# Two local-attention layers as one pipeline of 16 tiles, with the feed-forward part inside the slots

## What was changed

Both layers run as one loop of 22 slots over 16 tiles. The feed-forward part goes by pairs of tiles: pair p is shifted in slot 2p+5, normalised and sent through the first product and GELU in slot 2p+6, and through the output product and the update in slot 2p+7. Its buffers in PSUM are those of the attention, between their other uses. The weights of both layers have buffers of their own and are loaded at the start; the scaled rotary table of the second layer is made in slot 2. The causal input of the first sequence is made in slots 18 to 21. The clearing of the stacks is gone: the causal score products read only the rows that hold data. All reads of the stacks are issued in the layers' block. The diff, cut to its core:

```diff
-    def clear(self, pool, n):
-
-        stack, half = (self.QS + self.KS)[n], P // 2
-        pool.memset(stack[half:P, :, :].rearrange("p h s -> p (h s)").bitcast(F32), 0.0).then_inc(self.cleared.sem, 1)
-        pool.wait_ge(self.cleared.sem, self.cleared.at(n))
...
                 env["load_attention"](sp, 0)
+                env["load_ffn"](sp, 0)
+                env["load_attention"](sp, 1)
+                env["load_ffn"](sp, 1)
...
+class FeedForward:
...
+    def own_half(self, pool, p):
+        lo, hi = self.tiles(p)
+        after(pool, self.hb, p - 1)
+        if p % 2 == 0:
+            after(pool, self.xs_ps, p - 1)
+            pool.tensor_copy(self.LAST[:, :], self.S[:, hi - 1, self.HALF:D])
+        pool.tensor_copy(self.HC[:, :, 0:self.HALF], self.S[:, lo:hi, 0:self.HALF]).then_inc(self.own.sem, 1)
+
+    def power(self, pool, p):
+        pool.wait_ge(self.var.sem, self.var.at(p))
+        pool.tensor_tensor(self.rs[:, :], self.ve[:, :], self.mhalf[:, 0:self.PT], ALU.pow).then_inc(self.rstd.sem, 1)
+
...
+    def turn(self, pe, p):
+        pe.wait_ge(self.hb.sem, self.hb.at(p))
+        for t in range(self.PT):
+            last = pe.transpose(self.TP[:, t * P:(t + 1) * P], self.HB[:, t, :], self.ident[:, :])
+        last.then_inc(self.tp.sem, 1)
+
+    def chunk(self, pe, p, out, c, gate):
+        m, at = self.CH[c], (self.HID if gate else 0) + c * P
+        return pe.matmul(out[0:m, :], self.weights[self.layer(p)][0][:, at:at + m], self.HF[:, :], start=True, stop=True)
+
+    def first_chunk(self, pe, p):
+        pe.wait_ge(self.hf.sem, self.hf.at(p))
+        self.chunk(pe, p, self.FIRST[:, 0:self.W], 0, True)
+        self.chunk(pe, p, self.FIRST[:, self.W:2 * self.W], 0, False).then_inc(self.mm.sem, 1)
+
+    def gate_chunks(self, pe, p):
+        for c in (1, 2):
+            last = self.chunk(pe, p, self.GATES[:, (c - 1) * self.W:c * self.W], c, True)
+        last.then_inc(self.mm.sem, 1)
+
+    def linear_chunks(self, pe, p):
+        for c in (1, 2):
+            last = self.chunk(pe, p, self.LINEAR[:, (c - 1) * self.W:c * self.W], c, False)
+        last.then_inc(self.mm.sem, 1)
+
+    def out(self, pe, p):
+        w2t = self.weights[self.layer(p)][1]
+        pe.wait_ge(self.z.sem, self.z.at(p))
+        for t in range(self.PT):
+            for c, m in enumerate(self.CH):
+                last = pe.matmul(self.OB[:, t, :], self.Z[0:m, c, t * P:(t + 1) * P], w2t[0:m, c, :],
+                                 start=(c == 0), stop=(c == len(self.CH) - 1))
+        last.then_inc(self.w2.sem, 1)
...
+    def first_gelu(self, act, p):
+        after(act, self.z, p - 1)
+        act.wait_ge(self.mm.sem, self.mm.at(p, 1))
+        self.gelu(act, p, 0).then_inc(self.ge.sem, 1)
+
+    def other_gelus(self, act, p):
+        act.wait_ge(self.mm.sem, self.mm.at(p, 2))
+        self.gelu(act, p, 1)
+        self.gelu(act, p, 2).then_inc(self.ge.sem, 1)
+
+
+    def statistics(self, dve, p):
+        dve.wait_ge(self.own.sem, self.own.at(p))
+        dve.wait_ge(self.moved.sem, self.moved.at(p))
+        for t in range(self.PT):
+            last = dve.bn_stats(self.st[:, t, :], self.HC[:, t, :])
+        last.then_inc(self.var.sem, 1)
+        dve.wait_ge(self.var.sem, self.var.at(p, 1))
+        for t in range(self.PT):
+            last = dve.bn_aggr(self.mv[:, t, :], self.st[:, t, :])
+        last.then_inc(self.var.sem, 1)
+        dve.wait_ge(self.var.sem, self.var.at(p, 2))
+        dve.tensor_scalar(self.ve[:, :], self.mv[:, :, 1], EPS, None, ALU.add).then_inc(self.var.sem, 1)
+
+    def normed(self, dve, p):
+        dve.wait_ge(self.rstd.sem, self.rstd.at(p))
+        after(dve, self.tp, p - 1)
+        for t in range(self.PT):
+            last = dve.tensor_scalar(self.HB[:, t, :], self.HC[:, t, :], self.mv[:, t, 0:1], self.rs[:, t:t + 1],
+                                     ALU.subtract, ALU.mult)
+        last.then_inc(self.hb.sem, 1)
...
+    def first_product(self, dve, p):
+        after(dve, self.w2, p - 1)
+        self.weights_in(dve, p)
+        dve.wait_ge(self.ge.sem, self.ge.at(p, 1))
+        self.product(dve, p, 0).then_inc(self.z.sem, 1)
+
+    def other_products(self, dve, p):
+        dve.wait_ge(self.mm.sem, self.mm.at(p))
+        dve.wait_ge(self.ge.sem, self.ge.at(p))
+        self.product(dve, p, 1)
+        self.product(dve, p, 2).then_inc(self.z.sem, 1)
+
+    def update(self, dve, p):
+        lo, hi = self.tiles(p)
+        dve.wait_ge(self.w2.sem, self.w2.at(p))
+        dve.wait_ge(self.xb.sem, self.xb.at(p))
+        dve.tensor_tensor(self.S[:, lo:hi, :], self.OB, self.XB[:, :, :], ALU.add).then_inc(self.upd.sem, 1)
...
+    ITEMS = DEPTH * NT
+    SLOTS = range(ITEMS + 6)
+    PAIRS = ITEMS // 2
...
             @block.gpsimd
             def _(pool):
                 for n in SLOTS:
+                    if n == 1:
+                        pool.memset(cin.ONES[:, :].bitcast(F32), TWO_ONES).then_inc(cin.ones_ok.sem, 1)
                     if has(n, 0):
-                        i, b, t = tile(n)
+                        i = n
+                        L, b, t = tile(i)
                         after(pool, q["hps"], i - 2)
+                        if L >= 1:
+                            after(pool, ffn.upd, (i - NT) // 2)
                         pool.tensor_copy(xst[i % 2][:, :], S[:, b * TB + t, :]).then_inc(q["xst"].sem, 1)
                     if has(n, 2):
-                        i, b, t = tile(n - 2)
+                        i = n - 2
                         after(pool, q["rot"], i, 2)
                         pool.tensor_tensor(A1[:, Q_], A1[:, Q_], A2[:, Q_], ALU.add).then_inc(q["radd"].sem, 1)
+                    p = pair(n, 6)
+                    if p is not None:
+                        ffn.power(pool, p)
                     if has(n, 1):
-                        i, b, t = tile(n - 1)
+                        i = n - 1
                         after(pool, q["rot"], i, 1)
                         pool.tensor_tensor(A1[:, K_], A1[:, K_], A2[:, K_], ALU.add).then_inc(q["radd"].sem, 1)
                         after(pool, q["ssm"], i)
                         after(pool, q["qkn"], i - 1, 2)
                         after(pool, q["qkn"], i - 1, 1)
                         pool.tensor_tensor(rn[:, :], ss[:, :], mhalf[:, :], ALU.pow).then_inc(q["rn"].sem, 1)
-                    if n == NT + 1:
-                        ffn.power(pool, 0)
-                ffn.weights_in(pool)
-                ffn.add_bias(pool, 0)
-                pool.wait_ge(ffn.q["xb"].sem, ffn.q["xb"].at(ffn.base))
-                for n in range(L * NB, (L + 1) * NB):
-                    env["causal_input"].clear(pool, n)
-                after(pool, q["xadd"], END)
-                ffn.add_bias(pool, 1)
-                ffn.power(pool, 1)
-                if cin:
-                    pool.memset(cin.ONES[:, :].bitcast(F32), TWO_ONES).then_inc(cin.ones_ok.sem, 1)
-                    for n in range(NB):
-                        for kind in (cin.LAST, cin.IN):
-                            cin.power(pool, kind, n)
+                    if n == ITEMS + 2:
+                        cin.power(pool, cin.LAST, 0)
+                    if n == ITEMS + 3:
+                        cin.power(pool, cin.IN, 0)
+                    p = pair(n, 5)
+                    if p is not None:
+                        ffn.add_bias(pool, p, q["xadd"])
+                        ffn.own_half(pool, p)
+                for kind in (cin.LAST, cin.IN):
+                    cin.power(pool, kind, 1)
...
+                        p = pair(n, 6)
+                        if p is not None:
+                            after(pe, ffn.moved, p)
+                        p = pair(n, 7)
+                        if p is not None:
+                            after(pe, ffn.z, p)
...
+                    p = pair(n, 7)
+                    if p is not None:
+                        if has(n - 1, 0):
+                            after(pe, q["rot"], n - 1, 2)
+                        else:
+                            after(pe, q["xadd"], min(n - 5, ITEMS - 1))
+                        ffn.out(pe, p)
...
+                    if n == ITEMS + 4:
+                        pe.wait_ge(cin.w_ok.sem, 1)
+                        cin.project(pe, 0)
+                    p = pair(n, 6)
+                    if p is not None:
+                        if not has(n, 4):
+                            after(pe, ffn.moved, p)
+                        ffn.turn(pe, p)
...
+                    p = pair(n, 5)
+                    if p is not None:
+                        ffn.shift_tokens(pe, p, q["xadd"])
+                    p = pair(n, 6)
+                    if p is not None:
+                        if has(n, 1):
+                            after(pe, q["ek"], n - 1)
+                        elif has(n, 3):
+                            after(pe, q["ept"], n - 3, 1)
+                        ffn.first_chunk(pe, p)
+                        if has(n, 4):
```

(164 more changed lines are left out.)

469 lines of the change are left out of this document (184 added, 285 removed).

## The computation

```python
x = x + _layernorm(conv(_layernorm(x)))
x = x + _layernorm(layers(_layernorm(x)))          # the stage that is changed
x = x + _layernorm(causal_attention(_layernorm(x)))
x = x + _layernorm(moe(_layernorm(x)))

def _layer(x, wqkv, qs, ksc, wo, lg, lb, w1, b1, w2, b2):   # called twice
    h = shift_token(x)                 # upper half of the features from the token before
    q, k, v = split(h @ wqkv)          # 8 heads of 64
    q = l2norm(q) * qs
    k = l2norm(k) * ksc
    q, k = rotary_xpos(q, k)
    o = local_attention(q, k, v)       # windows of 64, each with the one before
    x = x + o @ wo
    h = shift_token(x)
    mu = h.mean(-1, keepdims=True)
    var = h.var(-1, keepdims=True)
    h = (h - mu) / sqrt(var + 1e-05) * lg + lb
    a, g = split(h @ w1 + b1)          # 341 columns each, as chunks of 128, 128 and 85
    h = a * gelu(g)
    return x + h @ w2 + b2
```

## Baseline

| what | before |
|---|---|
| median of 3 runs | 460.1 us |
| the profiled execution, its own time | 459.91 us |
| its span on the slowest core | 458.0 us |
| PE, DVE, ACT, POOL busy (share of the span) | 72%, 65%, 50%, 43% |
| first and second layer's first copy of a tile | 32.2 us, 150.2 us |
| last update by the feed-forward part | 265.8 us |
| first causal scores | 296.7 us |
| granted clock of TensorE, mean of the core | 0.89 of full speed |

### Profiler output for the unedited kernel

One profiled execution on the slowest core, in us unless ns is written; L12 is line 12 of the kernel. 1 busy time (PEld: TensorE's weight loads), 2 busy tenths in 40 slices (PEclk: granted clock), 3 DMA queues, 4 the chain that ended last, 5 costly groups with the idle time before them and its releaser, 6 DMA issues.

```text
span 458.0 us, 7884 instructions; the slowest of 8 cores (452.3 to 458.0 us)
## 1 busy us (share of the span) xinstructions
PE 327.6 (72%) x2700; PEld 199.9 (44%) x2700; DVE 297.7 (65%) x781; ACT 229.8 (50%) x576; POOL 199.0 (43%) x252
## 2 busy tenths in 40 slices
PE   0506899995678489999749745080479999896990
PEld 0202467764555146777536333030235554363540
DVE  2555888977451688889654554091267784657987
ACT  1353677775322367877732544010256666824481
POOL 0435877745210578676251220210245446605273
PEclk9958999999698989999979896585589999998996
DMA  6452112110030311111100004544100000000001
GB/s 136 129 157 56 25 25 48 26 28 22 1 97 6 67 29 31 29 45 25 26 0 1 9 0 122 157 96 92 68 19 4 3 3 3 0 2 1 1 11 35
DMA packets 16753, 18.76 MB, mean 41 GB/s; under 512 B 6382, under 2 KB 13194, under 8 KB 16010
## 3 DMA queue, kind: packets, MB, share of 16 engines
q1 hardware_dynamic: 16186, 18.00, 15.7%
q10 hardware_dynamic: 528, 0.26, 0.3%
HBM read 11.70 MB, written 2.10 MB: 30 GB/s over the span
## 4 chain that ended last, share of the span: by engine, by line
PE 35%; DVE 13%; DMA 9%; POOL 4%; issue 3%; ACT 2%; SPq 1%; DVEq 0%; POOLq 0%; ACTq 0%
DMA q_stack<-neg_max_parts 5%; PE o_t_quad L1398 4%; PE scores_a L1359 3%; PE scores_b L1386 3%; DMA k_stack<-qk_split 3%; DVE maxima L1553 2%; DVE h_normed L139 2%; PE scores_b L1796 2%; PE o_ps L728 1%; PE scores_ps L759 1%; PE qk_ps L798 1%; DVE k_stack L1969 1%; PE o_ps L1137 1%; PE scores_a L1361 1%; PE scores_ps L1121 1%
## 5 line engine op out<-in xcount | busy, mean ns | idle before, releaser
L1553 DVE TENSOR_REDUCE maxima<-scores_a 128x1 f32<-128x512 f32 (+3 forms) x128 | 53.5, 485 | 39.3 <-PE scores_a L1361 39.1
L1504 ACT ACTIVATE probs_t<-scores_b 128x512 f32<-128x512 f32 (+1 forms) x96 | 44.5, 523 | 43.6 <-PE scores_b L1386 42.7
L1359 PE MATMUL scores_a<-k_stack,q_stack 128*128 128x512 bf16 (+3 forms) x128 | 38.3, 333 | 19.8 <-DMA k_stack<-qk_split 17.0
L676 POOL TENSOR_TENSOR rnorm<-sumsq,mhalf 128x16 f32<-128x16 f32 x16 | 46.6, 2911 | 3.6 <-DVE sumsq L1000 2.7
L1386 PE MATMUL scores_b<-q_stack,k_stack 128*128 128x512 bf16 (+3 forms) x128 | 32.9, 317 | 16.1 <-DMA q_stack<-neg_max_parts 15.5
L672 POOL TENSOR_TENSOR rot_a<-rot_a,rot_b 128x512 f32<-128x512 f32 x16 | 20.4, 1274 | 33.9 <-DVE rot_b L990 33.9
L1323 POOL TENSOR_SCALAR_AFFINE_SELECT probs_t<-probs_t 128x384 f32<-128x384 f32 x64 | 24.6, 410 | 15.8 <-ACT probs_t L1504 15.5
L1361 PE MATMUL scores_a<-mk 128*128 128x128 bf16 x128 | 29.9, 235 | 0.0
L1359 PEld LDWEIGHTS scores_a<-k_stack,q_stack 128*128 128x128 bf16 x128 | 13.0, 104 | 37.1 <-DMA k_stack<-qk_split 17.5
L668 POOL TENSOR_TENSOR rot_a<-rot_a,rot_b 128x512 f32<-128x512 f32 x16 | 25.2, 1577 | 0.0
L1303 POOL CAST neg_max_parts<-neg_max 16x128 bf16<-16x128 f32 x8 | 2.2, 281 | 51.5 <-ACT neg_max L1496 51.5
(11 more groups left out here) (233 smaller groups left out, 936.6 us busy)
## 6 DMA issues: line engine op xcount, KB each, us to landing
vx<-v SPq DMA_DIRECT2D x32, 130.0 KB, 2.3
q_stack<-qk_split SPq DMA_DIRECT2D x12, 192.0 KB
k_stack<-qk_split SPq DMA_DIRECT2D x12, 192.0 KB
wq<-in_L_ffn_wqkv SPq DMA_DIRECT2D x2, 768.0 KB, 6.0
qk_split<-qk_parts SPq DMA_DIRECT2D x2, 768.0 KB, 7.8
w_routed<-in_L_ffn_Wr SPq DMA_DIRECT2D x1, 1024.0 KB, 8.2
w<-in_L_ffn_w SPq DMA_DIRECT2D x2, 341.0 KB
rot_const<-c_rot SPq DMA_DIRECT2D x1, 512.0 KB, 6.1
```

Of the source, the lines that this page charges most:

```text
L676: pool.tensor_tensor(rn[:, :], ss[:, :], mhalf[:, :], ALU.pow).then_inc(q["rn"].sem, 1)
L1359: pe.matmul(o, q[:, h, i * P:(i + 1) * P], k[:, h, 0:(i + 1) * P], start=True, stop=False, skip_group_check=True)
L1504: act.activation(PT[n % 3][c][:, lo:hi], B[:, lo:hi], ACT.Exp).then_inc(ex.sem, 1)
L1553: last = dve.tensor_reduce(MX[u % 2][:, m % MG, i:i + 1], A[:, OFF[i]:OFF[i] + (i + 1) * P], AX, ALU.max)
```

## A guess before measuring

TensorE was taken to set the pace: 78 us to slot 6, 149 for five pairs and 60 for the last slots put the last update near 287, against 265.8; less about 8, some 10 us longer: 470 us, between 446 and 486.

## Measured

Run time went up by 18.7%.

The changed kernel takes 546.8 us (median of 4 runs, 540.8 to 551.0) where the kernel before takes 459.4 us beside it. The ratio is 1.187, with a 95% interval of 1.173 to 1.201: 87 us slower. In some executions the cores of one die are granted a lower clock and take some per cent longer; ratios with an interval, and the time of the kernel with Identity in place of GELU, leave these out.

What follows compares the result with a forecast made beforehand.

Steps and rivals of the forecast that it cites:

- the instruction that holds the pipeline: Even slots: GpSimd's power ahead of the K add and rnorm makes VectorE wait 6 us, TensorE's turn about 6.5 us.
- the work that moves: TensorE in the layers: the feed-forward part moves into the slots, an estimated 4.6 us a pair.
- a pair of slots at 29.7 us: Layers' loop: 16.6 us for two slots, 4.6 of feed-forward and 8.5 of waits; five pairs give 149 us.
- at GELU (2 predicted): ScalarE: GELU behind the exponentials, with its table load, costs 2 us more before the next slot's values product.
- the layers start where they started: Start of the sum: slot 6 begins 46 us after the layers, at 78 us.
- the causal part starts as before, or a little earlier: Behind the layers: about 8 us return, as the first sequence's causal parts no longer wait for the second's statistics.
- the last six slots: End of the layers: 60 us, from 24 bare, 9 feed-forward, 12.5 waits and 13 of the last pair's latency.
- an update 21 us later: End of the layers: last update near 287 us against 265.8 before; with about 8 us returned, some 10 us longer.
- the strongest counter-case: Layers: waits only 2 to 3 us a pair, tails and 7.26 us clearing hold saved; 436 us; chance of faster 0.28.

## Looking back

### Why the prediction missed the size

**The cause of the measured outcome.** The changed kernel is slower because two engines that work in order were given waits ahead of work that was ready. On GpSimd the power of a pair's variances stands ahead of the K add and rnorm, and the bias sum and the copy of the own half stand ahead of the next Q add; with the power moved alone the kernel went from 549.5 to 513.2 us, and with all three to 503.7. On SyncE the loads of the other layers' weights and all reads of the stacks stand ahead of the ends of two blocks; with these put back alone it took 525.1 us. With both it took 476.3 us. That is 73 of the 87 us; the kernel before took 472.3 us beside it, but 459.4 us beside the result, and what is left is not explained.

**Right: the instruction that holds the pipeline.** Slower was forecast with a chance of 0.47 only, in a range (446 to 486 us) that held both signs. The prediction said that GpSimd's power ahead of rnorm would hold VectorE for 6 us and TensorE for 6.5 us in every even slot. Measured 5.0 and 6.2 us. The Trainium skill ("PSUM — Partial Sum Buffer", Engine vs sequencer instructions) says that the queues of ScalarE, VectorE and GpSimd are strictly first in, first out; the trace agrees, with 10.5 us in which GpSimd stood idle, 9 of them with the inputs of the K add behind the power already there.

**Right: the work that moves.** Two slots at 8.3 us and 4.6 us of feed-forward work make 21.2 us of TensorE a pair; the measured 27.0 us at a clock of 0.82 are 22.1.

**Wrong: a pair of slots at 29.7 us.** The prediction added 16.6, 4.6 and 8.5 us of waits. Measured 37.9 us, and 37.2 us as the mean of five (35.3 to 36.3 us on the other seven cores). Two terms were missed. The waits were 10.9 us and not 8.5: beside the 6.2 us (6.5 predicted) and the 1.5 us at GELU (2 predicted) TensorE also waits 2.1 us in the odd slot for the Q half, whose add stands behind the bias sum and the copies on GpSimd, and 1.1 us for the shifted tokens. (With bias sum and own-half copy moved the wait for the Q half fell to 1.4 us only: ahead of the Q add GpSimd also copies the next tile, which in the second layer needs a pair's update.) And the clock was taken as that of the kernel before, 1.00 in this part, where TensorE was busy without a break (196.07 to 204.37); with waits in it, it was 0.82, which is 5 us a pair, nearly as much as the longest wait. From GpSimd's Q add in slot 6 (92.2 us) to that in slot 16 (279.1 us) it took 187 us where 149 were predicted: 38 us, the largest single error.

**Wrong: the layers start where they started.** The sum began at "46 us after the layers, at 78", so it took 32 us for their start. They started at 46.4 us, and slot 6 followed 45.6 us later, as predicted. SyncE issues 34 more transfers in the block ahead, two stretches of these issues took 6.2 and 6.3 us instead of about 1, and every engine waits for the block's end. This is 14.2 us; with those loads in the next block the start was 31.3 us.

**Wrong: the causal part starts as before, or a little earlier.** The prediction gave 8 us back because the first sequence's parts are ready at once. They were: the store came 1.7 us behind the last update, where it came 10.4 us behind it before. But the reads of both sequences stood in the layers' block, and TensorE's first scores came 43.2 us behind the store where they came 20.5 us. The question which block ends behind which transfer was not asked, though the diff shows it. This is 22.7 us.

**Too short: the last six slots.** 60 us were predicted, though the parts named for them add up to 58.5. From the Q add in slot 16 (279.1) to the last update (346.5) it took 67.4 us. The sum had another slip: an update 21 us later, less the 8 us given back, is 13 us and not some 10. Both are small beside the 77 us between 470 and 546.8.

**What became of the strongest counter-case.** The prediction's strongest case for a faster kernel had waits of 2 to 3 us a pair and 436 us. Even with the GpSimd order mended and the transfers put back the waits are 6.7 us a pair, the clock is 0.94 and the period 29.6 us. The layers then take 255.5 us, where they took 244.0 us as two separate pipelines: what the saved tails and the 7.3 us stalls of the clearing give is more than used up by these waits and the clock. Which of them would have to go for the single pipeline to win was not tried, apart from ScalarE's table loads: with Identity in place of GELU, in the otherwise unedited kernel, the period fell by 2.4 us.

### What to carry to other kernels

When a new stage is woven into a software pipeline, write out for each in-order engine what stands behind each new wait, and let the new work wait behind the old work that is already ready; here the same instructions in another order on the least busy compute engine were worth 46 us. Take the issuing engine as one of these engines: a transfer that is issued early, in a block whose end every engine waits for, can delay all of them even though nobody needs its data yet. And where TensorE is the bottleneck at full clock, price a wait at its own length plus the slower stretch behind it: here, a pair of slots, 10.9 us of waits and 5 us of clock.

### What the runs showed of the hardware

- Slow stretches stood behind short waits too. After TensorE's wait of 2.1 us for the Q half the granted clock was 0.66 over 3.0 us, in which it waited another 1.1 us, and then 0.50 for 4.3 us, while TensorE was busy without a break. With the power, the bias sum and the copy moved, a wait of 2.4 us was followed by 3.5 us at 0.59 (us, busy, count, clock):

```profile
130.50:134.00 3.50, 3.50 (x10) 0.59 0.00 0
```

- A switch from Exp to GELU cost just the load itself. ScalarE's timeline of the changed kernel:

```profile
190.18 1.14 ACT L987 ACTIVATE probs<-scores_ps,score_neg_max 128x128 f32<-128x128 f32 x4
191.34 1.28 ACT L622 ACT_TABLE_LOAD   x1
192.63 0.48 ACT L622 ACTIVATE ffn_gelu<-ring,b 128x256 f32<-128x256 f32 x1
```

The Trainium skill ("ScalarE: Activation LUTs", What ACT_TABLE_LOAD costs) gives about 1283 ns for the load and about 1380 ns more for a drain. The load agrees with the 1.28 us here; of a drain nothing shows, as the load begins 0.02 us after the last Exp and GELU starts 0.01 us after the load. Here the measurement decides: 1.3 us a switch.
- The start of the layers differed by core and run while all weights were issued in the block ahead: 36.6 to 55.9 us over the eight cores of five profiled executions. With the other layers' weights issued a block later it was 28.9 to 31.5 us over two, and in the kernel before 28.8 to 32.7 us.
